# A Flamingo-style stack on eight cores: combine weights copied in DRAM, the first keys spread by two engines, new order tables

## The chip, the cores and the metric

The kernel runs on the 8 cores of one Trainium2 chip (two dies of four cores). Each core takes 8 of the 64 sequences; nothing is exchanged between cores. The metric is the device time of the slowest core in microseconds, the median of the runs shown. The engines of a core are TensorE (PE; its weight loads are listed as PEld), VectorE (DVE), ScalarE (ACT), GpSimd (POOL) and SyncE (SP), which issues the DMAs here.

## What is computed

`x` is 64 sequences of 64 tokens of width 128, `ctx` is 64 x 64 context tokens of width 96. Four layers follow, each `x = x + tanh(g) * attention(layernorm(x), ctx)` and then `x = x + tanh(g) * experts(layernorm(x))`:

```
L0: 16-head cross attention (head width 8);  32 experts of width 64, top 6 of them, chosen by groups, and a shared one
L1: 16-head cross attention, clipped scores;  8 experts of width 256, top 2, and a shared one
L2: 8-head cross attention (head width 64);   8 experts of width 128, top 2, and a shared one
L3: 2-head attention over context and latents, masked;  4 experts with layer norms, top 2, a layer norm at the end
```

In L0 and L1 an expert's hidden values are scaled by a token's combine weight (zero where the expert isn't chosen) before the down projection:

```
o = silu(g) * u @ dn.T
acc = acc + c[:, None] * o
```

All arithmetic is float32.

## The kernel before

A core holds 512 tokens as four tiles of 128, in two halves (groups) of two tiles, so that attention of one half can run beside experts of the other. There are eight phases, A0 F0 A1 F1 A2 F2 A3 F3, each for half 0 and half 1; F0.1 is the first expert phase, half 1.

Every engine runs one list of instructions. It is put together from small programs (Python generators) by `in_turn`, which takes steps in the order of a table: `TENSOR_ORDER`, `SCALAR_ORDER`, `VECTOR_ORDER`, `POOL_ORDER`. A word such as `upF0.0*3` means three more steps of the program `upF0.0`. So the order on each engine is written out by hand or by a planner, and an instruction that waits holds up all that stands behind it on its engine.

The steps that matter here:

- `keysA0`, `keysA1`, `keysA2`, `keysA3`: keys and values of the four attentions from the context, all near the start (lines 731 to 1310).
- `A0.0`, `A0.1`, ...: an attention's steps on TensorE: turn the normed rows, queries, scores of tile 0 and 1 (L874), the turned probabilities (L882) and the weighted values (L891). For L0 and L1 the keys are spread first: GpSimd multiplies the keys of a tile by a mask `diag` so that eight heads fit one matmul (`keys_spread_pool`, L854), two instructions of 128x512 for each tile.
- `frontF0.0`: turn the normed rows, router logits (L1610), and later the turned combine weights (L1639). VectorE does the choice of experts in between and copies the weights to `cw_rows` (L1992).
- `upF0.0`: a chunk's gate and up projections (L1663, L1664). `gateF0.0`: ScalarE's tanh (L1736) and VectorE's two products (L1785, L1792) for it. `scaleF0.0`: GpSimd multiplies the product by the combine weights (L1772). `downF0.0`: the down projection (L1689). F0 has 17 chunks for each half (one shared), F1 18 (two shared). Up chunks may run up to 14 chunks ahead of the down chunks (14 product buffers).

How the combine weights get to `scaleF0`: a weight belongs to an expert and a token, but GpSimd needs it on all 64 partitions of that expert's hidden units. So SyncE stores `cw_rows` to a scratch tensor in DRAM (L588), waits until it is in and until the previous half is done with the tile, and loads it back with a broadcast over the partitions (L598). In F0 a chunk has two experts, one in partitions 0 to 63 and one in 64 to 127; the load is four pieces of four chunks, each as two DMAs of 64 partitions. In F1 it is two pieces of 128 partitions. GpSimd waits for a piece at its first chunk.

SyncE's list: the loads of the start in one row (context, x, weights, bias rows, experts of F0, weights of the attentions), then for each half the store and loads of the combine weights, the experts of F1 behind those of F0.0, the experts of F2 and F3 behind those of F1.0.

On GpSimd the program `constants` has four steps before the change: the identity, a power for the context's norm, a fill of the mask with ones together with fills of ones in the value tiles, the cutting of the mask, and last other fills.

## Time and profile before

| | |
|---|---|
| time, median of 3 runs | 268.85 us (268.83 to 269.45) |
| the profiled execution | 269.14 us; span of its slowest core (core 3) 267.4 us |
| spans of the 8 cores | 263.0 to 267.4 us |
| PE busy | 243.1 us, 91% of the span |
| DVE, ACT, POOL busy | 194.2 us (73%), 111.8 us (42%), 105.9 us (40%) |
| chain that ended last | PE 72%, DVE 12%, issue 5%, DMA 4%, POOL 3%, ACT 2% |
| longest wait of GpSimd for the combine weights | 25.9 us in 4 waits |
| HBM traffic | 18.81 MB read, 0.34 MB written |

How to read it: the profile is of one execution; times run from the span's start on a core. Busy shares are means over stages with different limits. The chain that ended last is followed back from the last instruction, at each step to what released it. "Idle before" of an instruction is how long its engine stood still ahead of it, and the name behind it is what came last. TensorE's granted clock is given as a share of 2.4 GHz; it has two levels, 2.4 and 1.2 GHz.

### The profile page before, as it was taken

What the parts mean: (1) busy time and instruction counts of PE and PEld (TensorE: products, weight loads), DVE (VectorE), ACT (ScalarE), POOL (GpSimd) and SP (SyncE); (2) the same over time, 40 slices, a digit from 0 to 9 for tenths busy, and PEclk for the clock granted to TensorE, in tenths of its full rate; (3) what the DMA queues carried; (4) which work ended last, traced back from release to release, by engine and by line L of the source; (5) the groups of instructions that cost most, each with busy time, mean ns of one, the idle gap of its engine ahead of it and who ended that gap; (6) DMA issues with size and microseconds to landing.
All of it is one profiled execution on the core that took longest, in us unless ns stands there. A gap on an engine that the chain in (4) does not pass through costs nothing.

```text
span 267.4 us, 5593 instructions; the slowest of 8 cores (263.0 to 267.4 us)
## 1 busy us (share of the span) xinstructions
PE 243.1 (91%) x2000; PEld 197.0 (74%) x2000; DVE 194.2 (73%) x685; ACT 111.8 (42%) x259; POOL 105.9 (40%) x163
## 2 busy tenths in 40 slices
PE   7699999799989999999999999999989997876693
PEld 7337767689966998779987889878966784555583
DVE  4867599467889668996776978647577588756973
ACT  2377653432142613344323542244524641762272
POOL 2675303565153972047422546440026424222410
PEclk9999999869999999999999999999999999999888
DMA  7995002996009400086004000000000000000001
GB/s 157 235 369 164 4 0 61 245 319 230 1 5 215 101 2 1 29 297 257 2 1 161 0 2 0 4 0 2 2 0 1 0 4 0 0 2 1 1 12 29
DMA packets 6091, 19.51 MB, mean 73 GB/s; under 512 B 1600, under 2 KB 2544, under 8 KB 5680
## 3 DMA queue, kind: packets, MB, share of 16 engines
q1 hardware_dynamic: 6064, 19.16, 24.4%
q8 instruction: 16, 0.26, 0.4%
q14 instruction: 11, 0.09, 0.1%
HBM read 18.81 MB, written 0.34 MB: 72 GB/s over the span
## 4 chain that ended last, share of the span: by engine, by line
PE 72%; DVE 12%; issue 5%; DMA 4%; POOL 3%; ACT 2%; SPq 0%; POOLq 0%; DVEq 0%
PE ps L1663 14%; PE ps L1689 13%; PE ps L1664 12%; PE ps L891 3%; PE ps L882 3%; PE ps L731 3%; PE ps L2076 2%; PE ps L874 2%; DMA work<-c_scratch 2%; PE ps L2091 2%; PE ps L1104 1%; PE ps L1145 1%; PE ps L1064 1%; DMA ctx<-in_ctx 1%; PE ps L1075 1%
## 5 line engine op out<-in xcount | busy, mean ns | idle before, releaser
L1772 POOL TENSOR_TENSOR work<-work 128x256 f32<-128x256 f32 x64 | 45.4, 727 | 47.7 <-DMA work<-c_scratch 25.9
L1736 ACT ACTIVATE work<-ps 128x256 f32<-128x256 f32 x88 | 33.4, 383 | 65.6 <-PE ps L1664 65.2
L1689 PE MATMUL ps<-raw,work 128*128 128x128 f32 x352 | 48.4, 277 | 1.8 <-POOL work L1772 1.8
L1785 DVE SCALAR_TENSOR_TENSOR work<-work,ps 128x256 f32<-128x256 f32 x88 | 36.4, 414 | 18.3 <-ACT work L1736 17.3
L1689 PEld LDWEIGHTS ps<-raw,work 128*128 128x128 f32 x352 | 44.8, 192 | 5.0 <-POOL work L1772 2.2
L1663 PE MATMUL ps<-yT_expert,raw 128*128 128x256 f32 x144 | 45.6, 399 | 0.8 <-ACT vd L1305 0.6
L1664 PE MATMUL ps<-yT_expert,raw 128*128 128x256 f32 x144 | 43.6, 385 | 0.0
L1792 DVE SCALAR_TENSOR_TENSOR work<-work,ps 128x256 f32<-128x256 f32 x88 | 36.5, 415 | 1.7
L1664 PEld LDWEIGHTS ps<-yT_expert,raw 128*128 128x128 f32 x144 | 27.9, 194 | 4.0
L1663 PEld LDWEIGHTS ps<-yT_expert,raw 128*128 128x128 f32 x144 | 23.8, 194 | 5.3 <-DVE work L1792 1.8
L663 POOL TENSOR_TENSOR raw<-raw,minus_half 128x2 f32<-128x2 f32 (+3 forms) x13 | 10.8, 836 | 32.1 <-DVE raw L695 18.3
L854 POOL TENSOR_TENSOR attn<-kT,diag 128x512 f32<-128x512 f32 x16 | 16.3, 1043 | 9.6 <-PE ps L874 9.4
L663 POOL TENSOR_TENSOR attention_rstd<-attention_rstd,minus_half 128x2 f32<-128x2 f32 x8 | 5.6, 700 | 24.1 <-DVE attention_rstd L650 24.1
L663 POOL TENSOR_TENSOR expert_rstd<-expert_rstd,minus_half 128x2 f32<-128x2 f32 x6 | 4.2, 702 | 25.5 <-DVE expert_rstd L650 25.5
L997 DVE TENSOR_REDUCE attn<-ps 128x16 f32<-128x1024 f32 x8 | 9.8, 1222 | 3.0 <-PE ps L874 3.0
L954 ACT ACTIVATE attn<-ps 128x1024 f32<-128x1024 f32 x8 | 8.2, 1024 | 8.5 <-PE ps L882 8.5
L1750 POOL TENSOR_TENSOR ys<-expert_yt,cw 128x256 f32<-128x256 f32 x14 | 8.7, 644 | 6.3 <-DVE cw L1964 6.3
L2173 ACT ACTIVATE raw<-ps,cols 128x128 f32<-128x128 f32 (+1 forms) x24 | 10.8, 492 | 0.8 <-PE ps L2076 0.7
L2076 PE MATMUL ps<-raw 128*128 128x128 f32 (+1 forms) x48 | 10.3, 342 | 0.2 <-ACT raw L2162 0.2
L1663 PE MATMUL ps<-work,raw 128*128 128x256 f32 x32 | 10.2, 400 | 0.1
L891 PEld LDWEIGHTS ps<-vd_small,attn 128*64 128x64 f32 x256 | 8.9, 148 | 1.7 <-issue 0.7
L2091 PE MATMUL ps<-raw 128*128 128x128 f32 x64 | 9.8, 288 | 0.0
(252 smaller groups left out, 445.6 us busy)
## 6 DMA issues: line engine op xcount, KB each, us to landing
work<-c_scratch SPq DMA_DIRECT2D x16, 256.0 KB, 7.3
raw<-in_experts SPq DMA_DIRECT2D x3, 1152.0 KB, 14.4
raw<-in_experts SPq DMA_DIRECT2D x4, 768.0 KB, 10.5
work<-c_scratch SPq DMA_DIRECT2D x4, 512.0 KB, 5.5
raw<-in_experts SPq DMA_DIRECT2D x2, 960.0 KB, 13.3
w_x<-in_w_x SPq DMA_DIRECT2D x1, 896.0 KB, 17.2
w_c<-in_w_c SPq DMA_DIRECT2D x1, 576.0 KB, 9.5
raw<-in_experts_up SPq DMA_DIRECT2D x1, 512.0 KB, 10.9
```

Of the source, the lines that this page charges most:

```text
L663: pool.tensor_tensor(out, source, K.minus_half[:, 0:source.shape[1]], ALU.pow).then_inc(ready, 1)
L854: last = pool.tensor_tensor(V.kbd[i][:, y, :, :], K.kT[p][:, t, y, :].unsqueeze(1).to_broadcast([P, HP, SEQ]), K.diag[:, :].unsqueeze(2).t ...
L891: last = mm(bank[O_SMALL[i]][half(y), j * n:(j + 1) * n], V.pT[i][:, j, half(y)], K.vd[p][:, TG * g + i, y, j, :], start=True, stop=True)
L1663: mm(bank[:, 0:GC], weight(K, p, j, 0), moving, start=True, stop=True)
L1664: mm(bank[:, GC:2 * GC], weight(K, p, j, 1), moving, start=True, stop=True).then_inc(K.gu_psum.sem, 1)
L1689: last = nc.tensor.matmul(d_bank[:, i * P:(i + 1) * P], prod[:, i * P:(i + 1) * P], weight(K, p, j, 2), start=False, stop=j == J - 1 and i ...
L1736: act.activation(V.th[n % 3], K.bank[up_bank(p, g, j)][:, 0:GC], ACT.Tanh, scale=0.5).then_inc(K.th_ready.sem, 1)
L1772: pool.tensor_tensor(prod, prod, V.c[:, r, :], ALU.mult).then_inc(K.hid_made.sem, 1)
L1785: dve.scalar_tensor_tensor(out=V.gate[n % 2], in0=V.th[n % 3], scalar=1.0, in1=bank[:, 0:GC], op0=ALU.add, op1=ALU.mult).then_inc(K.gate_m ...
L1792: dve.scalar_tensor_tensor(out=V.prod[n % PRODS], in0=V.gate[n % 2], scalar=0.5, in1=bank[:, GC:2 * GC], op0=ALU.mult, op1=ALU.mult).then_ ...
L2076: mm(K.bank[UP3[g][n % len(UP3[g])][c]][:, 0:width], K.w1[:, e, c * P:(c + 1) * P], V.ysT[g][n % len(V.ysT[g])], start=True, stop=True).th ...
L2091: last = mm(out[:, i * D:(i + 1) * D], V.hid[g][(2 * n + c) % len(V.hid[g])][:, i * P:(i + 1) * P], K.w2[:, 2 * e + c, :], start=c == 0, s ...
```

## The change

- The F0 combine weights are stored eight times over, for each of the two experts of a chunk, so that the scratch holds 16 copies of 16 rows, by one DMA with a broadcast source. The load reads copy k for partitions 8k to 8k+7, all 128 partitions in one DMA. The pieces are now of 2, 2, 4, 4, 4 chunks. In F1 there is one copy as before, and the pieces are of 2, 2, 4.
- SyncE waits for the last piece of F0.0 before it loads the experts of F1, and for the last piece of F1.0 before those of F2.
- The mask is made by a program of its own, `diagonal`, with a semaphore of its own, ahead of the fills, which now come behind the first spread.
- For A0.0 alone, GpSimd spreads the first half of each tile's keys and VectorE the second (`first_keys_spread_vector`). TensorE's scores wait for both.
- The load of the bias rows stands behind those of the transposed context, of the context weights and of the router.
- All four order tables are new from the first line to the last.

The diff, cut; of the tables the parts around A0, F0 and the end of F2.0 are shown:

```diff
-SPREAD_PIECES = {F0: 4, F1: 2}
+COPIES = {F0: 16, F1: 1}
+SPREAD_PIECES = {F0: ((0, 2), (2, 4), (4, 8), (8, 12), (12, 16)), F1: ((0, 2), (2, 4), (4, 8))}
 TENSOR_ORDER = """
-keysA0*2 A0.0*2 keysA0 A0.0 keysA1 keysA2*2 A0.0 keysA2 A0.0 keysA2 keysA1 A0.0*2 keysA2 A0.0 keysA3 keysA2*3
-frontF0.0 A0.1 frontF0.0 keysA3 A0.1 upF0.0 keysA3 upF0.0*3 frontF0.0 A0.1*2 downF0.0 upF0.0*3 A0.1 upF0.0*3 downF0.0
-A0.1 upF0.0 A0.1 upF0.0*2 A0.1 upF0.0 downF0.0 upF0.0 downF0.0*2 upF0.0 downF0.0 upF0.0 frontF0.1 downF0.0*2 frontF0.1
-upF0.1 downF0.0*4 upF0.1 downF0.0*5 upF0.1 frontF0.1 upF0.1*3 A1.0 upF0.1 A1.0 upF0.1 A1.0 upF0.1 downF0.1 upF0.1 A1.0
-upF0.1 downF0.1 A1.0 upF0.1 downF0.1 A1.0 upF0.1 A1.0*2 downF0.1 upF0.1 downF0.1*2 A1.0*2 upF0.1 A1.0 downF0.1*2 A1.0
...
+keysA0*2 A0.0 keysA0 A0.0 keysA2 A0.0 keysA1 keysA2*2 A0.0 keysA2 A0.0 keysA2 keysA1 A0.0*2 keysA2 A0.0 keysA3 keysA2
+A0.1 keysA2 frontF0.0 keysA3 frontF0.0 keysA3 upF0.0*2 A0.1 upF0.0 A0.1 frontF0.0 upF0.0 A0.1 downF0.0 upF0.0*3 A0.1
+upF0.0*2 A0.1 upF0.0 A0.1 upF0.0 downF0.0 A0.1 upF0.0*2 downF0.0*2 upF0.0 downF0.0 upF0.0 downF0.0*3 frontF0.1 upF0.0
+frontF0.1 downF0.0 upF0.0 downF0.0 upF0.1 downF0.0*6 upF0.1 downF0.0 upF0.1*2 frontF0.1 upF0.1 downF0.1 A1.0 upF0.1
+A1.0 upF0.1 A1.0 upF0.1*2 A1.0 upF0.1 downF0.1*3 upF0.1 A1.0 downF0.1*3 A1.0*2 upF0.1 downF0.1 A1.0 upF0.1 A1.0*2
...
 SCALAR_ORDER = """
-gates keysA0*2 A0.0*2 keysA0 keysA1 keysA2 A0.0 keysA0 gates keysA2 A0.0*2 keysA2*2 A0.0 keysA2 keysA1 keysA3 keysA2*2
...
+gates keysA0*2 A0.0*2 keysA0 gates keysA2 keysA1 keysA2 keysA0 A0.0*2 keysA2 A0.0 keysA2 keysA1 A0.0 keysA2 keysA3
...
 VECTOR_ORDER = """
-padded context normA0.0*2 context normA0.0 padded normA0.0 normA0.1*2 padded A0.0*4 rows normA0.1*2 A0.0*4 normF0.0*3
-keysA3 normF0.0 frontF0.0*4 keysA3 frontF0.0*3 gateF0.0*2 frontF0.0 gateF0.0*3 frontF0.0 gateF0.0*2 A0.1*2 gateF0.0*2
...
+context normA0.0 padded normA0.0 context normA0.0 padded normA0.0 padded spread*2 normA0.1 A0.0 normA0.1 A0.0 rows
+normA0.1 A0.0*3 normA0.1 A0.0*3 normF0.0*3 keysA3 normF0.0 keysA3 frontF0.0*6 gateF0.0 frontF0.0*2 gateF0.0*2
+frontF0.0 A0.1 gateF0.0*2 A0.1 gateF0.0*5 A0.1 gateF0.0*3 A0.1 gateF0.0*7 A0.1*2 gateF0.0 A0.1*2 normF0.1 gateF0.0*2
...
 POOL_ORDER = """
-constants*2 normA0.0 resets constants*2 spreadA0.0.0 spreadA0.0.1 constants spreadA0.1.0 normA0.1 normA0.0
...
+constants*2 normA0.0 diagonal spreadA0.0.0 constants spreadA0.0.1 spreadA0.1.0 spreadA0.1.1 normA0.1 normA0.0
+constants resets normF0.0 keysA3 spreadA1.0.0 scaleF0.0*2 normA0.1 scaleF0.0*5 spreadA1.0.1 scaleF0.0*3 normF0.1
...
-    K.scratch = {p: nc.dram_tensor(f"c_scratch_{p}", (GROUPS, EXPERTS[p], GC), F32, kind="Internal").ap()
+    K.scratch = {p: nc.dram_tensor(f"c_scratch_{p}", (GROUPS, COPIES[p], SPREADS[p], GC), F32,
+                                  kind="Internal").ap()
-    sp.dma_start(K.rows[:, :], A["rows"].to_broadcast([P, N_ROWS])).then_inc(K.rows_loaded, 16)
     load(K.cT[A1][0:DC, :], "ctxT", K.ctxT_loaded)
     load(K.w_c[0:DC, :], "w_c", K.w_c_loaded)
     load(K.router[:, :], "router", K.router_loaded)
+    sp.dma_start(K.rows[:, :], A["rows"].to_broadcast([P, N_ROWS])).then_inc(K.rows_loaded, 16)
     load_experts(F0)
...
     sp.wait_ge(K.k3T_psum, 1)
+    sp.wait_ge(K.c_loaded[F0][0][-1], 16)
     load_experts(F1)
     spread_weights(nc, sp, K, F0, 1)
     spread_weights(nc, sp, K, F1, 0)
     sp.wait_ge(K.down_done.sem, K.down_done.ended(F0, 1))
+    sp.wait_ge(K.c_loaded[F1][0][-1], 16)
     load_experts(F2)
...
 def spread_weights(nc, sp, K, p, g):
-    m = 2 if p == F0 else 1
-    for x in range(m):
-        sp.dma_start(K.scratch[p][g][x * E // m:(x + 1) * E // m, :], K.cw_rows[x:E:m, :]).then_inc(K.c_stored.sem, 16)
+    m = E // SPREADS[p]
+    copies = K.scratch[p][g].rearrange("(x c) r q -> x c r q", x=m)
+    sp.dma_start(copies.rearrange("x c r q -> r x c q"),
+                 K.cw_rows[0:E, :].unsqueeze(1).to_broadcast([E, COPIES[p] // m, GC])).then_inc(K.c_stored.sem, 16)
...
-    for i in range(n):
-        for x in range(m):
-            part = half(x) if m == 2 else slice(0, P)
-            first = x * SPREADS[p] + i * each
-            sp.dma_start(V.c[part, i * each:(i + 1) * each, :],
-                         rows[first:first + each, :].unsqueeze(0).to_broadcast([P // m, each, GC]))\
-                .then_inc(K.c_loaded[p][g][i], 16)
+    for i, (lo, hi) in enumerate(SPREAD_PIECES[p]):
+        sp.dma_start(V.c[:, lo:hi, :].rearrange("p r q -> p (r q)"),
+                     K.scratch[p][g][:, lo:hi, :].rearrange("x r q -> x (r q)").unsqueeze(1).to_broadcast([COPIES[p], P // COPIES[p], (hi - lo) * GC]))\
+            .then_inc(K.c_loaded[p][g][i], 16)
...
-    for y in range(2):
-        last = pool.tensor_tensor(V.kbd[i][:, y, :, :], K.kT[p][:, t, y, :].unsqueeze(1).to_broadcast([P, HP, SEQ]),
-                                  K.diag[:, :].unsqueeze(2).to_broadcast([P, HP, SEQ]), ALU.mult)
+        pool.wait_ge(K.diag_steps, DIAG_FILLED)
+        if i:
+            pool.wait_ge(K.fill, VD_FILLED)
+    for y in range(1 if (p, g) == (A0, 0) else 2):
+        last = keys_spread(pool, K, p, i, t, y)
     last.then_inc(K.kbd_ready.sem, 1)
+def keys_spread(engine, K, p, i, t, y):
+    return engine.tensor_tensor(K.v[p].kbd[i][:, y, :, :], K.kT[p][:, t, y, :].unsqueeze(1).to_broadcast([P, HP, SEQ]),
+                                K.diag[:, :].unsqueeze(2).to_broadcast([P, HP, SEQ]), ALU.mult)
+def first_keys_spread_vector(nc, dve, K):
+    for i in range(TG):
+        yield
+        if i == 0:
+            dve.wait_ge(K.k_ready, 1)
+            dve.wait_ge(K.diag_steps, DIAG_FILLED)
+        keys_spread(dve, K, A0, i, i, 1).then_inc(K.first_kbd, 1)
...
         pe.wait_ge(K.kbd_ready.sem, K.kbd_ready.value(p, g, i + 1))
+        if (p, g) == (A0, 0):
+            pe.wait_ge(K.first_kbd, i + 1)
...
-    pool.memset(K.diag[:, :], 1.0).then_inc(K.fill, 1)
-    pool.wait_ge(K.fill, 2)
+    pool.wait_ge(K.fill, 1)
+    pool.wait_ge(K.kbd_ready.sem, K.kbd_ready.value(A0, 0, 1))
...
+def diagonal_pool(nc, pool, K):
+    yield
+    pool.memset(K.diag[:, :], 1.0).then_inc(K.diag_steps, 1)
...
```

## Rows read from the trace of the kernel before

**Rows 1.** Cores: span and mean granted clock.

```profile
core 0: 263.1 us, clock 0.991
...
core 3: 267.4 us, clock 0.978
...
core 5: 265.1 us, clock 0.980
...
core 7: 267.3 us, clock 0.974
```

**Rows 2.** Chain of waits, core 3: start us, us, what.

```profile
43.21 6.14 DMA work<-c_scratch
```

**Rows 3.** Timeline, TensorE of cores 3, 5, 7: start, us, instruction, idle before.

```profile
50.26 0.71 PE L1689 MATMUL ps<-raw,work 128*128 128x128 f32 x4 [1.81 <-POOL work L1772]
48.85 0.71 PE L1689 MATMUL ps<-raw,work 128*128 128x128 f32 x4 [0.75 <-POOL work L1772]
49.52 0.71 PE L1689 MATMUL ps<-raw,work 128*128 128x128 f32 x4 [1.21 <-POOL work L1772]
```

**Rows 4.** Stretches, core 3 (PE, PEld, DVE, ACT, POOL, clock, DMA), then core 7.

```profile
40.00:50.00 10.00, 8.45 (x53) 6.06 (x45) 8.90 (x16) 4.84 (x10) 2.56 (x3) 1.00 0.45 119
50.00:58.00 8.00, 7.74 (x53) 6.79 (x54) 3.62 (x9) 1.41 (x2) 7.13 (x11) 0.57 1.03 276
...
core 7: us, PE busy (x), PEclk, DMA share, GB/s
...
50.00:58.00 8.00, 8.00 (x89) 0.79 1.02 283
...
220.00:232.00 12.00, 9.78 (x35) 0.74 0.00 0
```

**Rows 5.** Timeline, SyncE of core 3.

```profile
42.70 5.08 SPq L598 DMA_DIRECT2D work<-c_scratch  x8
...
75.93 1.13 SPq L588 DMA_DIRECT2D c_scratch<-cw_rows  x2
78.40 4.83 SPq L598 DMA_DIRECT2D work<-c_scratch  x8
```

**Rows 6.** Tile c_scratch: issue to landing of its loads.

```profile
DMA to landing us min/median/max: 4.0/6.7/10.1
```

**Rows 7.** Stretches, core 3: combine reads, then expert weights; DMA share, GB/s last.

```profile
50.00:53.00 3.00, 2.74 (x37) 2.58 (x38) 0.15 (x1) 0.00 (x0) 3.00 (x6) 0.65 1.04 242
...
122.00:124.00 2.00, 2.00 (x15) 1.82 (x14) 0.83 (x3) 0.60 (x1) 2.00 (x4) 1.00 1.00 413
```

**Rows 8.** Chain of waits, core 3: single steps of TensorE at full clock.

```profile
79.03 0.43 PE ps L1663 x2
...
79.89 1.02 PE ps L874 x8
...
88.10 1.04 PE ps L891 x32
```

**Rows 9.** Timeline, TensorE of core 3, turned weights of F0.1.

```profile
74.36 0.39 PE L1639 MATMUL ps<-ident,route 128*32 128x128 f32 x2 [0.81 <-DVE X L1797]
```

**Rows 10.** The page's costliest groups: GpSimd's product.

```profile
L1772 POOL TENSOR_TENSOR work<-work 128x256 f32<-128x256 f32 x64 | 45.4, 727 | 47.7 <-DMA work<-c_scratch 25.9
```

**Rows 11.** Timeline, core 3, the first spread, fills and scores.

```profile
11.91 4.04 POOL L854 TENSOR_TENSOR attn<-kT,diag 128x512 f32<-128x512 f32 x4 [0.15 <-POOL diag L2334]
...
13.98 0.17 DVE L2382 MEMSET zeros<- 128x128 uint32 x1
14.10 1.09 PE L874 MATMUL ps<-attn 64*64 64x512 f32 x8 [0.66 <-POOL attn L854]
```

**Rows 12.** Groups by form and line L752 on VectorE, core 3; min/median/max ns.

```profile
L1324 DVE TENSOR_TENSOR raw<-raw 128x512 f32<-128x512 f32 x1 | 0.7, 684 | 0.0
...
L752 DVE SCALAR_TENSOR_TENSOR X<-ps,rows,X x12: 339/351/353, 94.0 to 245.0; 128x128 f32<-128x128 f32 x12
L752 DVE SCALAR_TENSOR_TENSOR X<-attn,rows,X x4: 352/444/899, 25.7 to 60.6; 128x128 f32<-128x128 f32 x4
```

More of the change, by code:

```diff
@@ L91 @@
+A3.1 F3.0 A3.1 F3.0 A3.1*2 F3.0*4 A3.1*3 F3.0 A3.1*2 F3.0*2 A3.1*3 F3.0*2 F3.1*27
 """
 VECTOR_ORDER = """
[L94 to L97 removed]
@@ L120 @@
+normF2.0 scaleF1.1*4 scaleF2.0*2 normA2.1*2 scaleF2.0*5 normA3.0 normF2.1 scaleF2.1*2 A3.0*2 scaleF2.1*2 normA3.0
+scaleF2.1*3 normF3.0*2 normA3.1*2 normF3.0 F3.0*2 A3.1*2 normF3.1*2 F3.0 normF3.1 F3.1*2 F3.0 F3.1*2
 """
@@ L296, in allocate @@
     K.yc_made = signal("yc_made", {F2: len(BATCHES)})
-    K.c_stored = signal("c_stored", {F0: 32, F1: 16})
-    K.c_loaded = {p: [[once(f"c_loaded_{p}_{g}_{i}") for i in range(SPREAD_PIECES[p])] for g in range(GROUPS)]
+    K.c_stored = signal("c_stored", {F0: 16, F1: 16})
+    K.c_loaded = {p: [[once(f"c_loaded_{p}_{g}_{i}") for i in range(len(SPREAD_PIECES[p]))] for g in range(GROUPS)]
                   for p in SPREAD_PIECES}
@@ L340, in allocate @@
     K.fill = once("fill")
+    K.diag_steps = once("diag_steps")
+    K.first_kbd = once("first_kbd")
     K.w3T_psum, K.w3T_ready = once("w3T_psum"), once("w3T_ready")
@@ L592, in spread_weights @@
     sp.wait_ge(K.c_stored.sem, K.c_stored.ended(p, g))
-    rows, each = K.scratch[p][g], SPREADS[p] // n
-    for i in range(n):
-        for x in range(m):
-            part = half(x) if m == 2 else slice(0, P)
-            first = x * SPREADS[p] + i * each
-            sp.dma_start(V.c[part, i * each:(i + 1) * each, :],
-                         rows[first:first + each, :].unsqueeze(0).to_broadcast([P // m, each, GC]))\
-                .then_inc(K.c_loaded[p][g][i], 16)
+    for i, (lo, hi) in enumerate(SPREAD_PIECES[p]):
+        sp.dma_start(V.c[:, lo:hi, :].rearrange("p r q -> p (r q)"),
+                     K.scratch[p][g][:, lo:hi, :].rearrange("x r q -> x (r q)").unsqueeze(1).to_broadcast([COPIES[p], P // COPIES[p], (hi - lo) * GC]))\
+            .then_inc(K.c_loaded[p][g][i], 16)
 def x_ready(engine, K, p, g):
@@ L1767, in experts_pool @@
         pool.wait_ge(K.prod_made.sem, K.prod_made.value(p, g, j + 1))
-        piece, fresh = divmod(r, SPREADS[p] // SPREAD_PIECES[p])
-        if fresh == 0 and (p == F0 or (j - SH) % 2 == 0):
-            pool.wait_ge(K.c_loaded[p][g][piece], 32 if p == F0 else 16)
+        starts = [lo for lo, _ in SPREAD_PIECES[p]]
+        if r in starts and (p == F0 or (j - SH) % 2 == 0):
+            pool.wait_ge(K.c_loaded[p][g][starts.index(r)], 16)
         prod = V.prod[chunk_number(p, g, j) % PRODS]
@@ L2445, in vector_program @@
 def vector_program(nc, dve, K):
-    programs = {"padded": padded_vector(nc, dve, K), "context": context_normed_vector(nc, dve, K),
+    programs = {"padded": padded_vector(nc, dve, K), "spread": first_keys_spread_vector(nc, dve, K),
+                "context": context_normed_vector(nc, dve, K),
                 "rows": rows_scaled_vector(nc, dve, K), "keysA3": l3_context_vector(nc, dve, K), "prepare": l3_experts_prepare(nc, dve, K)}
```

98 lines of the change are left out of this document (46 added, 52 removed).

## The prediction

> **What bounds the kernel now.** I read the spans of the cores first, then the chain of waits, then the stretches with their granted clock, then the timeline around every place where TensorE stands still. The spans [rows 1] show something that the page of one core hides: the even cores need about 263.1 us and the odd ones up to 267.4, and the mean clocks go with it (0.991 against 0.974 to 0.980). The time is that of the slowest core, so it is the odd cores that count.
>
> Core 3 loses its time at one place. The combine weights of the first expert phase F0, half 0, go out to DRAM and come back copied over the partitions; the chain of waits holds that load for 6.14 us from 43.21 on [rows 2]. TensorE runs out of work at 48.45 (50.26 less the wait) and waits 1.81 us for the first product that GpSimd makes with those weights; cores 5 and 7 wait 0.75 and 1.21 at the same instruction [rows 3]. What follows costs more than the wait: in 50 to 58 us core 3 is granted 0.57 of the clock, core 7 0.79, so 0.43 x 8 = 3.4 us and 0.21 x 8 = 1.7 us are lost while TensorE is busy all through [rows 4]. Of the two levels, 2.4 and 1.2 GHz, core 3 has mostly the lower one there, right behind the wait. This is its whole loss against core 0: 0.991 - 0.978 is 0.013, of 267 us 3.5 us [rows 1]. Core 7 loses more in 220 to 232 us (0.74 of 12 us: 3.1 us), at the border to the third attention, which the change reaches only by its order tables. Elsewhere TensorE is nearly always busy: an order of work can't gain there.
>
> **The change, part by part.**
>
> *Store.* One DMA of 256 KB in 1 KB rows takes the place of two of 16 KB. Before, store issue to load issue is 78.40 - 75.93 = 2.47 us for the pair [rows 5]. A saved issue against 240 more short rows: I take 2.5. Below it can hardly go under 1.5; above, the nearest transfer of 256 KB on this page is the load, which lands after 4.0 to 10.1 us [rows 6]. Both ends are kept.
>
> *Load.* In F0 sixteen copies are read by eight partitions each, where 64 partitions read one row before. Before, these reads run at 242 GB/s with the DMA engines full (share 1.04), while the expert weights, each row read once, run at 413 GB/s at share 1.00 [rows 7]. So one row under many readers is slow, and copies should bring it near the second figure: 2 MB in 5.1 us, not 8.7. More important, the first piece is now one DMA of 256 KB, not two: I take the shortest landing seen, 4.0 us after issue [rows 6], for the 6.65 us before (issue at 42.70, in by 43.21 + 6.14 = 49.35) [rows 2, 5]. The gain is 2.6 us at the first product; it lies between 0 (copies don't help, same queueing) and 3.5.
>
> *Order behind it.* Between the turned combine weights and the first routed down chunk of F0.0 the new TensorE table puts two more up chunks, a weighted and a turned step, and one scores step less. From the chain: up 2 x 0.43, scores 1.02, weighted 1.04, turned about 0.9 [rows 8]; that is 1.7 + 1.04 + 0.9 - 1.0 = 2.6 us more cover. Together 5.2 us against a wait of 1.81: it goes, with 3.4 us to spare, even if the weights are made 1 us later. What is late next there is VectorE: it is busy 8.90 of 10 us in 40 to 50 [rows 4], and the up chunks moved ahead need it too. I count up to 1 us of waiting for it as a bound, and nothing in the sum.
>
> In F0.1 the new table leaves less: six up chunks (5.2), two scores (2.0), a turn, a query step and the shared down (1.3) make 8.5 us between the turned weights and the first routed down. Needed are 1.57 (74.36 to 75.93) + 2.5 + 4.0 + 0.73 for the product [rows 5, 6, 9, 10] = 8.8. So 0.3 us of waiting; I count it as nothing, but this is the thin place.
>
> *Gap before the weights of F0.1.* TensorE stands 0.81 us at 74.36 for VectorE's residual [rows 9]; the new table puts two up chunks between the last down of F0.0 and this step. Gain 0.8.
>
> *Start.* The mask is ready before the keys now, and GpSimd's work before the first scores is halved: four spreads take 4.04, so 1.01 instead of 2.02. But VectorE's half stands behind the zero fills, which end at 14.15 [rows 11]; the statistics of A0.1 moved behind the spreads let it begin some 0.7 earlier, the two fills moved into its chain take most of that back. With 0.68 for its half [rows 12] the scores begin at 14.1 to 14.8, against 14.10. One key step of A2 (0.87) now fits ahead of them. Against that the router of F0.0 goes behind the sixteen value matmuls of A3. I take 0 for the start, bounds -0.9 and +1.0.
>
> Do the two halves run side by side? VectorE's residual with two SBUF inputs takes 352 ns at best and up to 899 ns beside GpSimd's work, while the same instruction with one input from PSUM takes 339 to 353 in all 12 cases [rows 12]. So a VectorE instruction with both inputs in SBUF does wait for GpSimd here. The Trainium skill (SBUF — State Buffer, Who interferes with whom) says so as a rule: whichever of the two starts first holds the shared ports for its whole instruction. By that rule, and the trace agrees, the second GpSimd spread pushes VectorE's first half back by up to 1.01 us. That is a rival below.
>
> *Bias rows later.* The load moves behind three others, so the key weights arrive earlier. Its first reader, the tanh of the gates, stands in the new ScalarE table right behind the first value eviction; if the rows were late, the key evictions of A2, queued behind it on ScalarE, would wait. The key and value work of A0 hides the load; cost 0, at most 1 us without that cover.
>
> *New waits on SyncE.* The loads of F1 and F2 now wait until the combine loads before them are in. Queued behind are the next phase's store and loads, which are not due for tens of us. Cost 0; a cover gone here would show as an up chunk waiting for weights.
>
> **The sum.** Core 3: 267.4 - 1.81 - 3.4 - 0.8 = 261.4. Core 7: 267.3 - 1.21 - 1.7 - 0.8 = 263.6, as its clock loss at 220 us stays. Core 5: 265.1 - 0.75 - 0.8 = 263.5, its low mean clock being that of a later place. The slowest core decides: 263.6. The profiled execution took 269.14 for a span of 267.4, so 1.74 lies around it: 265.3 us. (269.14 stands 0.3 above the median of 268.85, which is inside what I can tell.)
>
> **The rivals.**
> 1. *No odd core loses clock at the later borders either.* Core 3 did not in this execution. Then all end near 261.4: 263.1 us. For it: the new tables move those borders. Against: core 7 lost 3.1 us there, and core 5, whose wait at the weights was the shortest, has a mean clock of 0.980 all the same.
> 2. *The halves in turn.* Scores begin about 1 us later and nothing behind catches up: 266.3. For it the 899 ns; against it, TensorE has key matmuls of A1 and A2 to do meanwhile.
> 3. *Copies don't speed the reads.* The first piece still is half the bytes, so F0.0 is safe; F0.1 waits about 1 us, and one clock loss of 1.7 follows on some core: 268.0.
> 4. *Slower: the wait moves to F0.1.* If store plus first piece take longer than the 6.5 us that I count, TensorE waits at the first routed down of F0.1, and the odd cores fall to half clock there as they did in F0.0. At 2 us over, the wait is 2.3 and the clock costs 3.4: 265.3 + 5.7 = 271.0. It decides from 0.7 us over on, if a core loses 3.4 (0.3 + 0.7 + 3.4 = 4.4, which makes 269.7); without a clock loss only from 4 us over. For it: 16 times the bytes written before anything can be read. Against: the pair's 2.47 is mostly not data.
>
> **How the numbers follow.** Forecast 0.47; rival 1 0.15, rival 2 0.10, rival 3 0.10, rival 4 0.13; the rest, no change, 0.05. A change of 0.3% (0.8 us) is about what a measurement here can tell from none. Faster: 0.47 + 0.15 + 0.10 + part of rival 3 = 0.77; same 0.09; slower 0.14. The forecast's own range is 264.2 to 266.6 (start and VectorE); the range that should hold it 8 times in 10 goes from 262.3 (rival 1 with the start's gain) to 269.8 (rivals 2, 3 and the foot of 4).
>
> **What would show it.** Right: no wait of TensorE for GpSimd's first product near 48 us, granted clock 1.00 through 50 to 58 on all cores; combine reads near 400 GB/s; the first product some 6.5 us after the store's issue; no gap before the weights of F0.1; odd cores that differ from the even ones only by losses at 190 to 232 us. Wrong: a wait of over 1 us at the first routed down of F0.1 with half clock behind it; a store that lands after more than 3.5 us; scores of A0.0 after 15 us; TensorE waiting for VectorE in 44 to 54 us for more than 1 us.

## The result: 2.65% slower, and the profile after

The changed kernel takes 276.24 us (median of 4 runs, 275.43 to 280.21) against 268.84 before (4 runs, 267.92 to 269.45): a ratio of 1.0265, 95% interval 1.0213 to 1.0316. The forecast was 265.3 us, with a range of 262.3 to 269.8. The profiled execution of the changed kernel is a slow one (280.21 us), which the ratio and the table further down leave out; the waits that are read from it here come back in the executions of the experiments.

Lines move by a few: L1689 is now L1711, L731 is L734, L1772 is L1794, L588 and L598 are L594 and L601, L874 is L896. First what came as forecast. Behind the old wait near 48 us, core 3 has the full clock where it had 0.57 [rows 4]. In all the stretches that follow, the clock is the third figure from the end:

```profile
50.00:58.00 8.00, 8.00 (x81) 7.29 (x79) 7.00 (x22) 3.01 (x6) 6.34 (x9) 1.00 0.74 198
...
86.00:94.00 8.00, 7.35 (x34) 6.69 (x35) 0.25 (x1) 1.22 (x2) 7.30 (x10) 0.57 0.53 138
```

The loss of clock is not gone, it has moved to 86 us, and again it stands behind waits. TensorE's timeline of core 3 (start, us, instruction, idle before it and what ended that):

```profile
14.84 1.09 PE L896 MATMUL ps<-attn 64*64 64x512 f32 x8 [0.57 <-DVE attn L865]
...
63.51 0.44 PE L734 MATMUL ps<-ident,expert_yt 128*128 128x128 f32 x2 [2.66 <-DVE expert_yt L658]
...
85.90 0.71 PE L1711 MATMUL ps<-raw,work 128*128 128x128 f32 x4 [2.52 <-POOL work L1794]
87.26 1.01 PE L1711 MATMUL ps<-raw,work 128*128 128x128 f32 x3 [0.65 <-POOL work L1794]
```

The 1.81 us of [rows 3] are gone; in their place stand 2.66 us before the turn of F0.1's normed rows, and 3.17 us at the first routed downs of F0.1, the thin place of the prediction. Who the first one waits for is read backwards on VectorE and GpSimd of the same core:

```profile
62.03 1.43 DVE L658 TENSOR_SCALAR expert_yt<-X,expert_mv,expert_rstd 128x128 f32<-128x128 f32 x2 [2.50 <-POOL expert_rstd L666]
```

```profile
55.13 2.14 POOL L1794 TENSOR_TENSOR work<-work 128x256 f32<-128x256 f32 x3 [1.40 <-DMA work<-c_scratch]
57.24 2.04 POOL L865 TENSOR_TENSOR attn<-kT,diag 128x512 f32<-128x512 f32 x2
59.24 2.09 POOL L1794 TENSOR_TENSOR work<-work 128x256 f32<-128x256 f32 x3
61.29 0.70 POOL L666 TENSOR_TENSOR expert_rstd<-expert_rstd,minus_half 128x2 f32<-128x2 f32 x1
```

GpSimd takes F0.1's norm (L666) only behind ten products and two spreads, and the fifth product (55.13) has waited 1.40 us for its piece of the combine weights. So the wait at 61 us is a wait for the combine weights as well, by way of GpSimd's order. That order alone is not new: before, the norm stood behind twelve products and began 19.1 us after the store's issue, as it does now (19.0; medians of the cores), and TensorE did not wait for it (0.05 us at most on a core). What is new is that TensorE comes to this turn 19.6 us after the store's issue, where it came after 21.4. SyncE of core 3 shows the first link; before, load stood 2.47 us behind store [rows 5]:

```profile
41.30 0.63 SPq L594 DMA_DIRECT2D c_scratch<-cw_rows  x1
44.47 3.24 SPq L601 DMA_DIRECT2D work<-c_scratch  x5
...
74.82 0.59 SPq L594 DMA_DIRECT2D c_scratch<-cw_rows  x1
78.00 2.40 SPq L601 DMA_DIRECT2D work<-c_scratch  x4
```

The store takes 3.17 and 3.18 us. The reads behind it, core 2, 48 to 54 us, when only they run:

```profile
DMA packets 477, 1.58 MB, mean 263 GB/s; under 512 B 56, under 2 KB 56, under 8 KB 476
```

263 GB/s against 242 before; 413 was the figure hoped for [rows 7]. The last piece is in 12.6 us after the first load's issue; with the same tables and one row for 64 partitions (all_but_copies, below) it is 12.6 us as well (medians of the cores).

### The profile page after: what moved, and what is told of

It reads as the page before. It is cut to its first block, busy times and chain, and to the rows that moved or that the text cites. A ratio compares the mean times of both kernels' runs of the same rounds, so it can differ in the third digit from the quotient of the medians.

```text
span 278.5 us, 5597 instructions; the slowest of 8 cores (267.1 to 278.5 us)
## 1 busy us (share of the span) xinstructions
PE 248.2 (89%) x2000; PEld 198.7 (71%) x2000; DVE 193.1 (69%) x687; ACT 112.3 (40%) x259; POOL 105.0 (38%) x161
## 4 chain that ended last, share of the span: by engine, by line
PE 58%; DVE 15%; DMA 8%; issue 8%; POOL 6%; ACT 4%; SPq 0%; POOLq 0%; DVEq 0%
PE ps L1711 12%; PE ps L1685 9%; PE ps L1686 9%; DMA work<-c_scratch 5%; PE ps L2098 3%; POOL work L1794 2%; PE ps L2113 2%; PE ps L904 2%; PE ps L913 2%; PE ps L734 2%; DMA c_scratch<-cw_rows 2%; DVE work L1807 2%; PE ps L1126 1%; PE ps L2143 1%; POOL raw L666 1%
## 5 line engine op out<-in xcount | busy, mean ns | idle before, releaser
L1794 POOL TENSOR_TENSOR work<-work 128x256 f32<-128x256 f32 x64 | 45.5, 728 | 60.4 <-DVE work L1814 35.4
L1711 PE MATMUL ps<-raw,work 128*128 128x128 f32 x352 | 50.5, 285 | 4.9 <-POOL work L1794 4.5
L1711 PEld LDWEIGHTS ps<-raw,work 128*128 128x128 f32 x352 | 46.8, 198 | 8.0 <-POOL work L1794 5.6
L1807 DVE SCALAR_TENSOR_TENSOR work<-work,ps 128x256 f32<-128x256 f32 x88 | 36.6, 416 | 21.4 <-ACT work L1758 20.9
L1686 PEld LDWEIGHTS ps<-yT_expert,raw 128*128 128x128 f32 x144 | 27.7, 192 | 3.8
L1685 PEld LDWEIGHTS ps<-yT_expert,raw 128*128 128x128 f32 x144 | 23.4, 193 | 7.4 <-DVE work L1814 3.7
L666 POOL TENSOR_TENSOR raw<-raw,minus_half 128x2 f32<-128x2 f32 (+3 forms) x13 | 10.9, 842 | 34.5 <-DVE raw L698 19.8
L865 POOL TENSOR_TENSOR attn<-kT,diag 128x512 f32<-128x512 f32 x14 | 14.3, 1042 | 12.4 <-PE ps L896 11.7
L666 POOL TENSOR_TENSOR attention_rstd<-attention_rstd,minus_half 128x2 f32<-128x2 f32 x8 | 5.6, 700 | 34.0 <-DVE attention_rstd L653 34.0
L1036 DVE RECIPROCAL attn<-ps 128x16 f32<-128x16 f32 x8 | 2.0, 255 | 17.7 <-PE ps L913 17.7
L1772 POOL TENSOR_TENSOR ys<-expert_yt,cw 128x256 f32<-128x256 f32 x14 | 8.8, 649 | 10.7 <-DVE cw L1986 6.4
L2098 PE MATMUL ps<-raw 128*128 128x128 f32 (+1 forms) x48 | 11.4, 369 | 0.2 <-ACT raw L2184 0.2
L1685 PE MATMUL ps<-work,raw 128*128 128x256 f32 x32 | 10.6, 415 | 0.5 <-ACT work L1743 0.4
L1686 PE MATMUL ps<-work,raw 128*128 128x256 f32 x32 | 10.2, 402 | 0.0
```

The costliest lines, as they stand in the source:

```text
L666: pool.tensor_tensor(out, source, K.minus_half[:, 0:source.shape[1]], ALU.pow).then_inc(ready, 1)
L865: return engine.tensor_tensor(K.v[p].kbd[i][:, y, :, :], K.kT[p][:, t, y, :].unsqueeze(1).to_broadcast([P, HP, SEQ]), K.diag[:, :].unsquee ...
L1685: mm(bank[:, 0:GC], weight(K, p, j, 0), moving, start=True, stop=True)
L1686: mm(bank[:, GC:2 * GC], weight(K, p, j, 1), moving, start=True, stop=True).then_inc(K.gu_psum.sem, 1)
L1711: last = nc.tensor.matmul(d_bank[:, i * P:(i + 1) * P], prod[:, i * P:(i + 1) * P], weight(K, p, j, 2), start=False, stop=j == J - 1 and i ...
L1794: pool.tensor_tensor(prod, prod, V.c[:, r, :], ALU.mult).then_inc(K.hid_made.sem, 1)
```

## The experiments

Each is named by its label. Medians over the runs that are compared; the kernel before has 266.0 to 267.2 us on its slowest core and 262.6 to 263.0 on its fastest, by the batch. The ratio is to the kernel before on the same chip.

| kernel | us | ratio (95%) | slowest core | fastest core |
|---|---|---|---|---|
| start_alone | 269.9 | 1.0009 (0.9971 to 1.0047) | 268.1 | 263.9 |
| start_gpsimd | 270.9 | 1.0068 (1.0033 to 1.0102) | 269.2 | 264.0 |
| copies_alone | 270.5 | 1.0070 (1.0039 to 1.0100) | 268.8 | 262.6 |
| pieces_alone | 267.6 | 0.9998 (0.9954 to 1.0042) | 265.9 | 263.0 |
| store_16_read_1 | 269.0 | 1.0033 (1.0000 to 1.0067) | 267.2 | 263.1 |
| distinct_rows | 267.0 | 0.9965 (0.9932 to 0.9998) | 265.2 | 262.5 |
| old_rows | 270.4 | 1.0065 (1.0026 to 1.0104) | 268.7 | 262.1 |
| copies_2 | 323.4 | 1.2049 (1.2009 to 1.2090) | 321.6 | 315.0 |
| all_but_copies | 272.3 | 1.0119 (1.0088 to 1.0150) | 270.5 | 266.9 |
| changed_pieces | 273.3 | 1.0156 (1.0105 to 1.0206) | 271.3 | 266.1 |
| changed_2_copies | 324.1 | 1.2093 (1.2041 to 1.2145) | 322.4 | 315.9 |
| changed_read_1 | 275.7 | 1.0265 (1.0207 to 1.0323) | 274.0 | 267.9 |
| changed kernel | 275.9 | 1.0265 (1.0213 to 1.0316) | 274.2 | 266.9 |
| old_tail_no_copies | 272.4 | 1.0166 (1.0101 to 1.0231) | 270.6 | 266.0 |
| old_tail_copies | 278.2 | 1.0327 (1.0223 to 1.0431) | 276.5 | 265.4 |
| spread_later_no_copies | 273.7 | 1.0167 (1.0113 to 1.0220) | 272.0 | 266.9 |
| spread_later | 276.8 | 1.0288 (1.0226 to 1.0351) | 275.0 | 266.5 |
| cover | 267.8 | 0.9968 (0.9938 to 0.9997) | 266.0 | 261.8 |
| cover_wait | 267.3 | 0.9972 (0.9933 to 1.0010) | 265.5 | 261.7 |

**Taking the change apart.** The three are made of parts of the diff. *copies_alone*: the kernel before with the store, the loads and the pieces of the change.

> The kernel before with only the copies: sixteen-fold store, the loads by 128 partitions, pieces of 2, 2, 4, 4, 4; old order tables, old start, no new waits on SyncE. Theory A (the copies cost the time: the store takes 3.15 us instead of 2.45 and the reads run at about 260 GB/s, so the first product and the later pieces come late): store to load issue 3.1 to 3.2 us, first product 4 to 6 us after the load's issue, TensorE's wait near 48 us stays at 1 to 2.5 us, and the time is 270 to 274 us. Theory B (the new tables cost the time, the copies are harmless): the wait near 48 us shrinks below 1.2 us and the time is 266 to 269 us. Theory C (both together only: the new tables put GpSimd's late products ahead of the norm of F0.1): 268 to 270 us, no wait near 60 us at the turn of F0.1.

*all_but_copies*: the changed kernel with the old store, loads and pieces.

> The changed kernel with the old store and loads of the combine weights (two stores of 16 KB, four pieces of two DMAs); new tables, new start, new waits on SyncE kept. Theory A (copies): 266 to 270 us, the waits at the turn of F0.1 (60 us) and at the first routed down of F0.1 (83 us) are under 0.7 us on all cores. Theory B (tables): 274 to 277 us, with waits at 60 us and 200 to 210 us as in the changed kernel. Theory C (both only together): 267 to 270 us.

*start_alone*: the kernel before with the new start and the tables up to the last keys of A2.

> The kernel before with only the new start: mask first, halves spread by VectorE and GpSimd, bias rows later, and the part of the order tables up to the last keys of A2; behind it the old tables, the old store and loads, no new waits on SyncE. The changed kernel's scores begin at 14.8 us against 14.1. Theory A and C: the later start costs 0.5 to 1.0 us: 269.3 to 270 us. Theory B as far as the start goes: it costs more than 1 us, 270 to 272 us. If the start is neutral: 268.5 to 269.2 us.

The copies cost 1.9 us on the old tables (0.70%) and 3.7 in the changed kernel (slowest core, 270.5 to 274.2); the rest of the change costs 3.2 without them (1.19%). No theory holds alone: both parts cost, and together (7.1 us) more than one by one (5.1), since the copies' part is larger where the new tables stand. The start alone can't be told from nothing on the slowest core (1.0009). Nor do the copies alone take the old wait away: near 48 us TensorE waits 1.12 us in the mean of the cores of copies_alone, and 1.30 before.

The fastest core says more than the median. It is at 266.9 with and without the copies, so the tables and the start slow every core, the fastest by 4.2 us (the start by 1.2), while the copies leave the fastest core where it was and slow others, not the same ones in each execution. Not all of the 4.2 us is work in another order: the fastest core loses 2.4 us to the clock before and 4.0 in all_but_copies. TensorE's timelines split it further (all_but_copies against before, means of the eight cores in the profiled executions): 1.6 us more idle time, 1.3 us more lost to the clock while it is busy, and the same 2000 matmuls take 1.5 us more at full clock (239.4 against 237.9). Why they take longer in the new order is open.

**The reads.** *distinct_rows* and *old_rows*: the kernel before, F0's loads redirected, so that F0 is scaled by other numbers. In short form:

```diff
-  rows[first:first + each, :]            # one row, 64 readers, just written
+  experts_F0[part, columns of the piece] # distinct_rows: each partition its own row
+  experts_F0[x, columns of the piece]    # old_rows: one row, 64 readers, old data
```

> The kernel before, but the F0 loads of the combine weights read from the expert weights instead of the scratch, each partition its own row, in the same sizes and pieces (so F0 is scaled by other numbers); store and waits stay. My prediction held that one row under many readers is what keeps these reads at 242 GB/s, and that rows of their own would run near 413 GB/s. If so: packets of 4 KB in 150 to 180 ns instead of 275 to 285 ns, the four pieces in by 5 to 6 us instead of 10, wait near 48 us gone, 265.5 to 267.5 us. Rival (the size of the packets or the writing into 128 partitions sets the rate, whoever reads the row): 240 to 290 GB/s as before, and 268 to 270 us.

> The kernel before, with the F0 combine loads reading one row of the expert weights for each 64 partitions, in the same sizes as the scratch's rows (so F0 is scaled by other numbers): many readers of one row that lay in DRAM since the start. Rows of their own from the same tensor had the first 256 KB in after 3.5 to 3.7 us on all cores and the first product after 4.9, one row just written 3.4 to 4.7 and 6.3. If the many readers cost it: first product 6 to 6.5 us after the load's issue, 268 us. If it is the fresh writing: 4.8 to 5.1 us, 266.5 to 267.3 us.

Rows of their own are read no faster: core 3, 46 to 52 us, in the state that the prediction called the cure.

```profile
DMA packets 438, 1.45 MB, mean 242 GB/s; under 512 B 90, under 2 KB 90, under 8 KB 434
```

So many readers of one row are not what holds the rate at 242 GB/s, and the 413 of [rows 7], the weights in rows of 9 KB (1152 KB over 128 partitions), were no measure for these 4 KB pieces. Only the first landing is steadier: 3.5 to 3.7 us on all eight cores (before 3.4 to 4.7, old_rows 3.4 to 5.3), the first product 4.90 us after the load's issue instead of 6.26 (median of the cores). That took the wait near 48 us away (0.18 us at most on a core) and was worth 0.35%. With old_rows one core had its first landing only after 5.3 us and waited 3.05 us near 48 us, and four others waited 0.3 to 1.7; the time rose by 0.65%, more than either theory allowed. So many readers scatter the first piece even where the row is old; they do not lower the rate. What it adds that the row was just written is not told apart: the first product starts 5.56 us after the load's issue from an old row, between the 4.90 and the 6.26.

*copies_2* and *changed_2_copies*: two copies instead of sixteen, in copies_alone and in the changed kernel.

```diff
-COPIES = {F0: 16, F1: 1}
+COPIES = {F0: 2, F1: 1}
```

> The kernel before with the copies' DMAs, but each of the two halves stored once (one store of 32 KB, the scratch holds 2 copies of 16 rows, each read by 64 partitions); loads by 128 partitions, pieces of 2, 2, 4, 4, 4. Over all cores the sixteen-fold store took 3.16 us to the load's issue (2.42 before) and its first piece landed 3.4 to 7.1 us after that issue, scattered over the cores. Theory E (the large store makes both: it is slow itself, and the reads right behind it are scattered): store 2.4 to 2.5 us, first piece 3 to 4 us on all cores, 266 to 267.5 us. Rival F (the one DMA over 128 partitions makes the scatter): store 2.4 to 2.5 us, first piece still 3.5 to 7 us, 268.5 to 270 us.

> The changed kernel with 2 copies instead of 16 (store of 32 KB, the rest of the change as it is). The changed kernel takes 276.2 us, its fastest core 266.9 and its slowest 274; with the old DMAs 272.3, 267 and 270.5. Theory E: the whole spread that the copies add goes, 271 to 272.5 us. Rival F: 274.5 to 276.5 us.

Both run 55 us longer, far from either forecast, and say nothing on what scatters the first piece. The load of copies_2, core 2, 56 to 72 us:

```profile
DMA packets 210, 0.87 MB, mean 54 GB/s; under 512 B 2, under 2 KB 2, under 8 KB 208
...
q1 hardware_dynamic: 208, 0.84, 12.8%
```

12.8% of 16 engines is 2 engines. The Trainium skill (DMA: Bandwidth & Descriptors, Rules for kernel authors) has it as a rule: the outermost dimension of a DMA's pattern bounds how many engines it runs on. The trace agrees, and it tells what the number 16 in the change is for: the load's outermost dimension is the copies. One thing these runs do show is the price of the store. SyncE of copies_2, core 3:

```profile
39.92 0.60 SPq L590 DMA_DIRECT2D c_scratch<-cw_rows  x1
41.85 9.79 SPq L597 DMA_DIRECT2D work<-c_scratch  x4
```

One DMA of 32 KB takes 1.93 us to the load's issue, where the pair of 16 KB took 2.42 and the sixteen-fold store takes 3.16 (medians of the cores): one DMA instead of two saves 0.5 us, and the copies cost 1.2.

**Store, load or pieces.** *pieces_alone*: the kernel before with pieces of 2, 2, 4, 4, 4. *store_16_read_1*: besides, the sixteen-fold store. *changed_pieces* and *changed_read_1*: the same two in the changed kernel. In short form:

```diff
 # pieces_alone, changed_pieces: one copy, two stores of 16 KB
 # store_16_read_1, changed_read_1: sixteen copies stored, copy 0 of each half read
+for i, (lo, hi) in enumerate(SPREAD_PIECES[p]):
+    for x in range(2): load V.c[half(x), lo:hi, :] from copies[x, 0, lo:hi, :]
```

> The kernel before with nothing but the pieces changed: 2, 2, 4, 4, 4 chunks instead of 4, 4, 4, 4, still one copy, two stores of 16 KB and two DMAs of 64 partitions for each piece. It tells the size of the first piece from the copies. If the size of the first piece is what brings the first product earlier: first product 1.5 to 3 us earlier than the 6.65 us after the load's issue, wait near 48 us under 0.5 us, time 265.5 to 267.5 us. If all DMAs share the engines and the first piece lands no earlier: wait 1 to 1.8 us, time 268.5 to 269.5 us.

> The other corner: the sixteen-fold store of 256 KB, but the load reads one copy only, in two DMAs of 64 partitions for each piece of 2, 2, 4, 4, 4. Theory E (store): 3.16 us to the load's issue, first product more than 6 us behind that, scattered over the cores by over 2 us, 269 to 271 us. Rival F (shape of the load): first product 5 to 5.6 us after the load's issue as with the small store, so 0.7 us late in all, 268 to 269 us.

> The changed kernel with its sixteen-fold store, but the F0 loads read one copy only, in two DMAs of 64 partitions for each piece of 2, 2, 4, 4, 4, as the kernel before read it; all else as changed. With the kernel before as the base, this store cost nothing that could be told (1.003), while store and sixteen-copy load together cost 1.007. Theory F (the sixteen-copy load in one DMA scatters the first piece from core to core): the changed kernel falls from 276.2 us to 271.5 to 273.5 us. Theory E (the store): it stays at 275 to 277 us.

> The changed kernel with one copy, the two stores of 16 KB and loads of 64 partitions as before, but the new pieces of 2, 2, 4, 4, 4. With the old pieces of 4 it took 272.3 us; with the same loads behind the sixteen-fold store 275.7. If the store is what costs 3.4 us between these two (its 0.74 us come out again as waits at 61 and 83 us, and as half clock): 271.5 to 273 us. If the two DMAs more for each half cost it (the pieces behind the first ones land later): 274.5 to 276.5 us.

pieces_alone came out between its forecasts: the first product starts 5.56 us after the load's issue instead of 6.26 and the wait near 48 us falls to 0.52 us (mean of the cores), but the time is that of the kernel before (0.9998). The chain tells where the copies' part lies. In the changed kernel, one step at a time, the slowest core goes 270.5 (old), 271.3 (pieces), 274.0 (store), 274.2 (load from sixteen copies). The store it is, with 2.7 us (the two intervals, 1.0105 to 1.0206 and 1.0207 to 1.0323, only just part); on the old tables the same store can hardly be told (1.0033). The store slows the fastest core too, from 266.1 to 267.9, and the load from sixteen copies gives 1.0 of that back. Counted from TensorE's timelines, means of the eight cores in the profiled execution of each (waits over 0.15 us; clock lost is half the time at 1.2 GHz; it comes in portions of 1.7 us on a core, 0.21 in the mean):

| kernel | wait at 47 to 51 | at 59 to 64 | at 80 to 90 | clock lost 47 to 100 | clock lost 190 to 245 | mean span |
|---|---|---|---|---|---|---|
| before | 1.30 | 0 | 0 | 0.85 | 1.07 | 265.0 |
| cover | 0 | 0.24 | 0 | 0 | 2.13 | 263.7 |
| all_but_copies | 0 | 0.55 | 1.03 | 0.21 | 2.99 | 269.5 |
| changed_pieces | 0 | 1.17 | 0.61 | 0.21 | 2.56 | 268.8 |
| changed_read_1 | 0 | 1.96 | 1.72 | 1.28 | 2.99 | 271.6 |

Between the last two lines only the store differs: 0.79 + 1.11 + 1.07 = 2.97 us more in the three columns, and 2.9 us more in the mean span (271.62 less 268.75). The 0.74 us of store came out about once at 61 us, once more and somewhat over at 84 us with F0.1's own store, and with them went a loss of clock. The last is the least certain, as each line of the table is one execution. The first routed downs of F0.1 on core 2 of changed_read_1 and core 3 of all_but_copies show it:

```profile
84.58 0.71 PE L1713 MATMUL ps<-raw,work 128*128 128x128 f32 x4 [1.89 <-POOL work L1796]
85.95 2.07 PE L1713 MATMUL ps<-raw,work 128*128 128x128 f32 x8 [0.66 <-POOL work L1796]
```

```profile
81.76 0.71 PE L1712 MATMUL ps<-raw,work 128*128 128x128 f32 x4 [0.46 <-POOL work L1795]
83.12 1.40 PE L1712 MATMUL ps<-raw,work 128*128 128x128 f32 x8 [0.65 <-POOL work L1795]
```

Behind them, 86 to 94 us, core 2 of the first has 0.79 of the clock, core 3 of the second all of it:

```profile
86.00:94.00 8.00, 8.00 (x74) 7.44 (x75) 1.02 (x4) 2.59 (x5) 6.00 (x8) 0.79 0.38 96
```

```profile
86.00:94.00 8.00, 8.00 (x106) 7.31 (x104) 4.19 (x13) 4.57 (x8) 7.05 (x9) 1.00 0.02 4
```

**The tables.** *spread_later* (with copies) and *spread_later_no_copies*:

```diff
-normA0.1 scaleF0.0*5 spreadA1.0.1 scaleF0.0*3 normF0.1
+normA0.1 scaleF0.0*8 normF0.1 spreadA1.0.1
```

> The changed kernel with one word moved in GpSimd's table: the spread of A1.0's second tile stands behind the norm of F0.1, not five products ahead of it. The trace of the changed kernel shows 2.04 us of spreads in front of that norm, and TensorE waiting 0.2 to 2.9 us for it at 60.5 us. If GpSimd's order makes that wait (theories A and C): the wait falls by 2.0 us to 0.9 us at most, the half clock behind it goes, and the time falls by 2 to 4 us to 272 to 274.5 us. Rival: what TensorE gains there it waits at the first routed down of F0.1 (83 us), and the time stays at 275.5 to 276.5 us.

> The changed kernel with the old store and loads (272.3 us), and GpSimd's spread of A1.0's second tile behind the norm of F0.1. There TensorE waits 0.4 to 1.3 us at 61 us on all cores for that norm. With the copies the same move gave nothing, since waits of up to 2.7 us stayed at 61 and 83 us. If the order of GpSimd costs the middle: the wait at 61 us is under 0.3 us and the time 270.5 to 271.8 us. If not: 272 to 273 us.

*old_tail_copies* and *old_tail_no_copies*: from the first step of F2 on, the remaining steps in the old order.

> The changed kernel with the order tables of the kernel before from the phase F2 on (all steps up to the last ones of F1.1 stay in the new order). In the changed kernel an undisturbed core (core 6) is at the end of F2.0 and A2.1 at 192.5 us against 192.4 before, and loses its 3.5 us behind that: waits of 0.69 and 1.50 us at 192.5 and 200.5, half clock from 227.5 on. Theory D (two causes: new tail about 3 us, copies about 4 us): 272.5 to 274 us. If the tail is harmless and the copies do all: 275.5 to 277 us. If the tail does all: 268.5 to 270 us.

> The same old tail, and besides the old store and loads: what is left of the change are the new start, the new tables up to F1.1 and the new waits on SyncE. Theory D: the whole loss of 3.2 us that the new tables showed without the copies is in the tail, so 267.5 to 269.5 us, about the kernel before; and below it (265 to 267.5 us) where the new order of F0.0 takes the wait near 48 us away from the odd cores, which cost core 3 1.81 + 3.4 us. Rival (the middle of the tables costs it, the waits at 60 and 82 us): 270.5 to 272.5 us.

Both repairs do what they say and neither pays. With the spread moved, F0.1's norm starts 17.3 us after the store instead of 19.0 (median of the cores) and the mean wait at 61 us falls from 1.68 to 0.86; the mean wait at 80 to 90 us is 1.55 then, 1.38 before the move, and some core still falls to half clock. The rival holds. Without the copies, too, the move takes the wait at 61 us from 0.55 to 0.31 us and gains nothing (1.0167 against 1.0119). The old tail brings the clock loss at 190 to 245 us back from 2.99 to 1.49 us (no copies, means) and the fastest core 0.9 us forward, but not the slowest; with the copies it is no better either (1.0327, above all forecasts). Theory D's second cause, 3 us in the tail, falls.

*start_gpsimd*: the new start, but both halves of a tile spread by GpSimd.

```diff
-    for y in range(1 if (p, g) == (A0, 0) else 2):   # and no "spread" on VectorE
+    for y in range(2):
```

> The new start alone, but GpSimd spreads both halves of both first tiles, as before; mask first, bias rows later, order of the start as changed, rest old. With VectorE's halves the scores began at 14.3 to 15.1 us against 13.9 to 14.1, because VectorE's first spread stands behind its zero fills (13.5 us) and takes 1.02 us, not 0.68. If VectorE's half is what is late: GpSimd's two spreads end at 13.4 us, scores at 13.5 to 13.9 us, the fastest core at 262.5 to 263.3 instead of 264 us. Rival (the fills of the value tiles and the key weights, not the halves, are late): scores at 14.3 us or later, the fastest core at 264 us.

The scores begin at 14.91 us (median of the cores), as with the halves (15.04; the changed kernel 14.88; before 13.89). The halves do collide: on core 3 of the changed kernel VectorE's first takes 1434 ns beside GpSimd's spread, its second 679 ns alone.

```profile
L865 DVE TENSOR_TENSOR attn<-kT,diag x2: 679/1056/1434, 13.3 to 14.6; 128x512 f32<-128x512 f32 x2
```

But without them it is no better, since something else is late. Core 2 of start_gpsimd, GpSimd, then TensorE:

```profile
11.74 2.04 POOL L865 TENSOR_TENSOR attn<-kT,diag 128x512 f32<-128x512 f32 x2 [0.51 <-ACT kT L828]
```

```profile
13.77 1.13 PE L1084 MATMUL ps<-ctxT,w_c 128*128 128x512 f32 x2 [0.65 <-DVE w_c L2406]
14.83 1.09 PE L894 MATMUL ps<-attn 64*64 64x512 f32 x8
```

The keys are spread at 13.78, but the new table puts a key step of A2 ahead of the scores, and this waits 0.65 us for VectorE's zero fill of the weights and takes 1.1. So in the changed kernel two things hold the scores: the key step on all cores, and behind it, on five of the eight, VectorE's half for another 0.57 us (the 14.84 above is one of them). Taking the halves away leaves the key step.

**What is worth keeping.** *cover*: the kernel before, the first routed down of F0.0 later by two up chunks and two attention steps. *cover_wait*: besides, SyncE's new wait ahead of the experts of F1.

```diff
-upF0.0*3 downF0.0 A0.1 upF0.0 A0.1 upF0.0*2 A0.1 upF0.0 downF0.0
+upF0.0*3 A0.1 upF0.0 A0.1 upF0.0 downF0.0 upF0.0 A0.1 upF0.0 downF0.0
+sp.wait_ge(K.c_loaded[F0][0][-1], 32)   # cover_wait, ahead of load_experts(F1)
```

> The kernel before with one thing changed in TensorE's table: the first routed down projection of F0.0 stands two up chunks and two steps of A0.1 later, about 3.7 us. It is the part of the change to which my sum gave 2.6 us. If the wait near 48 us and the half clock behind it are what sets the slowest core: no wait near 48 us, granted clock 1.00 in 50 to 58 us, 266 to 267.3 us (reads from rows of their own, which took the wait away too, gave 0.9965 of the time before). If the later borders set it anyway: 268 to 269 us.

> The kernel before with the first routed down projection of F0.0 moved behind two up chunks and two attention steps (0.9968 of the time before), and with one more of the change's edits: SyncE waits for the last piece of F0.0 before it loads the experts of F1. In the kernel before those loads share the DMA engines with the last pieces (last piece in after 13.9 us; 12.6 where the wait stands). I costed this wait at nothing. If that holds or if it helps: 266.5 to 267.8 us, no wait at 60 us. If the later loads of F1's experts delay its first up chunk: over 268.5 us.

cover is faster than both kernels: 267.75 us, 0.9968 (0.9938 to 0.9997). Core 3, which had 0.57 of the clock at 50 to 58 us:

```profile
46.00:50.00 4.00, 4.00 (x48) 3.33 (x47) 3.37 (x8) 2.93 (x6) 2.52 (x4) 1.00 0.95 220
50.00:58.00 8.00, 8.00 (x76) 7.17 (x75) 7.10 (x23) 2.75 (x6) 7.46 (x12) 1.00 0.99 263
```

All of the wait and of the clock behind it is gone on all cores (mean wait 1.30 to 0, mean clock loss 0.85 to 0), and the slowest core gains 1.1 us, since other cores lose at 190 to 245 us. The wait on SyncE can't be told from nothing.

## Why the prediction was wrong

The sum took the span of each odd core less three gains: the wait near 48 us, the half clock behind it, and 0.8 us ahead of the weights of F0.1. That the wait is one for the combine weights was right. The step that failed first is the load: the copies brought the first product no earlier. It starts 8.75 us after the store's issue, 8.68 before the change, where 6.5 were forecast; in F0.1 it starts 8.20 us after it, 7.55 before (medians of the cores). Besides, costs that were put at zero were there: at F0.1, at the start and in the tables.

- *Odd and even cores*: the premise was read off one execution, and it does not hold. In 94 other executions of the kernel before each of the eight cores is the slowest at times, and the medians of their spans lie between 264.6 and 265.0 us. In the execution that was read the even cores waited too, with no loss of clock behind it (1.00 in 50 to 58 us on core 6):

```profile
49.90 0.71 PE L1689 MATMUL ps<-raw,work 128*128 128x128 f32 x4 [1.48 <-POOL work L1772]
```

- *Store* (taken 2.5 us): 3.16, in all cores and kernels with sixteen copies. This term was mis-sized by 0.66, inside the bounds that were given: the saved issue is worth 0.5 us and the added rows (224, not 240) cost 1.2. What failed was to add it once where it enters every wait behind it. By the chain above it is worth 2.7 us of the slowest core.
- *Load*: the premise failed. Neither copies (263 GB/s) nor rows of their own (242) bring these reads near 413. The first piece landed 5.4 us after issue in F0.0 and 4.9 in F0.1 (median of the cores, up to 7.0 on single ones), not 4.0. The shortest landing seen was taken where the median of the row stood beside it [rows 6].
- *Order behind it*: right as far as it went. The wait near 48 us is gone on every core with the new tables, and cover shows it alone. But its price was taken too high: without the wait and the clock loss behind it the slowest core gains 1.1 us (cover), not the 2.9 that the sum gave core 7, since half clock then falls on other cores at 190 to 245 us (2.13 us in the mean, 1.07 before). And what was not looked for is the next customer of the late weights: F0.1's norm stands on GpSimd behind ten products, TensorE now comes for it 1.8 us sooner, and the sum followed only TensorE's path to the first product.
- *F0.1, the thin place*: store, first product and its 0.73 us were to take 7.2 us; they took 3.17 + 5.04 + 0.73 = 8.9 by the medians, 1.7 over. Rival 4 put its point of decision at 0.7 over; it decided. Its price of 2.3 us and 3.4 of clock is near what core 3 pays (3.17 and 3.4); the mean of the cores there is 1.38 us. It had 0.13, and it did not hold the second wait, at 61 us, nor the tables' cost.
- *Gap before the weights of F0.1*: right, the 0.81 us [rows 9] are gone.
- *Start* (taken 0, bounds to +1.0): +1.0 us at the scores, +1.2 on the fastest core. The key step that "now fits ahead" of the scores was counted as free; it holds them on every core. Rival 2's collision is real, and holds them 0.57 us longer on five cores, but without it they begin no sooner.
- *New waits on SyncE*: nothing that can be told, as costed (the one ahead of F1's experts, by cover_wait; the other not tried). *Bias rows later*: not tried by itself.
- *"An order of work can't gain there"*: it can lose there. The tables, which were weighed at F0 alone, take 4.2 us even on the fastest core, together with the start: TensorE stands idle longer and its matmuls take longer. The clock loss of the later borders, reached "only by its order tables", goes from 1.07 to about 3 us.

Open: which steps of the tables cost the slowest core the other 2.4 us (270.5 without copies against 268.1 with the start alone). Putting back the tail or GpSimd's order, each alone, returned nothing on it.
